# First feed-forward product over 128 rows, and half of the probability transposes in the score banks with scores issued one step ahead

### Which function is being tuned?

```python
# x: [4, 128, 64, 64]; each core has one image
x = x + L0_conv(gn(x))            # 7x7 local attention in 8 groups of 16 channels, softmax over 49 keys
t = to_tokens(x)                  # [4096, 128] per image
t = t + L1_attn(ln_t(t))
t = t + L1_ffn(ln_t(t))           # causal FFT convolution with 16 filters, M_phi and M_u products

def L1_attn(x):
    a = x.reshape(B, S, 16, 8) + theta
    cp = cumprod(cos(a), -1)
    attn = concat([cp[..., -1:], cp[..., 1:]], -1).reshape(B, S, E)
    x1 = layernorm(x + attn, gamma1, beta1)
    q = cos(phi) * cos(x1[..., :8])
    h = relu(q @ w1.T + b1)       # 8 inputs, 2048 hidden
    return layernorm(x1 + h @ w2.T + b2, gamma2, beta2)
```

### What does the change do?

The stacked operands `w1s` and `qT` of the first feed-forward product get 128 rows in place of 54, the rows from 54 on filled with zeros once by GpSimd. The four score banks become one tensor; the second part of each probability transpose goes to columns 256 to 511 of score banks 0 and 1 in place of `psT`, and waits until the scores there have been read. Scores of `u + 1` are issued in turn `u`, the values' product moves ahead of the second hidden tile and the second part of the transposes. ScalarE alternates exponentials and copies. All `pe_unread` of the loop go but those of `u == 0` (8 and 4 matmuls, in strips 0 to 2).

```diff
--- before.py
+++ after.py
@@ -361,7 +361,9 @@
         qstack = sb("st_qstack", [P, NPAIR, NST, NQB + 1], BF16)
         cell, power, one_cell, act_cell = sb("st_cell", [P, 1]), sb("st_power", [P, 1]), sb("st_one", [P, 1]), sb("st_act_cell", [P, 4])
         u_sb = keep["u"]
-        psS = [ctx.enter_context(nc.psum_tensor(f"st_psS{n}", [P, 512], F32)) for n in range(4)]
+        psS4 = ctx.enter_context(nc.psum_tensor("st_psS", [P, 4, 512], F32))
+        psS = [psS4[:, n] for n in range(4)]
+        turned = psS4[0:HALF, 0:2, TURN_COL:TURN_COL + 2 * P]
         psT = ctx.enter_context(nc.psum_tensor("st_psT", [P, 512], F32))
         psH = ctx.enter_context(nc.psum_tensor("st_psH", [P, 512], F32))
         psO = ctx.enter_context(nc.psum_tensor("st_psO", [P, 512], F32))
@@ -439,6 +441,7 @@
         def pe_keys(pe, i):
 
             wait(pe, "scores_read", 16 * i)
+            wait(pe, "pt_second", 8 * i)
             first = (KEPT if i else 0) * KCOLS
             half = (NX - first) // 2
             flat = pers["xpad"][:].rearrange("p h w -> p (h w)")[:, KCOLS * ROWS * i:KCOLS * ROWS * i + NX]
@@ -498,7 +501,7 @@
                         filters.pe_gmax(pe)
             if fin:
                 wait(pe, "tt_copied", i - 3)
-            wait(pe, "pt_second", 8 * i)
+            wait(pe, "pt_first", 8 * i)
             for y_ in range(ROWS):
                 mm = pe.matmul(psT[:, 64 * y_:64 * y_ + 64], pers["LA"][:, y_, :],
                                xn3[:, PAD + y_, PAD:PAD + WW], start=True, stop=True)
@@ -532,6 +535,7 @@
                 pe.wait_ge(S["v_copied"], 4 * (i + 1))
             else:
                 pe.wait_ge(S["scores_read"], 16 * i + 2 * u)
+                wait(pe, "pt_second", 8 * i + u - 2)
 
             for q in range(2):
                 col = PQ * (2 * r + q)
@@ -545,16 +549,16 @@
 
             pe.wait_ge(S["probs_ready"], 16 * i + 2 * u + part + 1)
             if part:
-                pe.wait_ge(S["pt_first"], 8 * i + u + 1)
+
+                pe.wait_ge(S["scores_read"], 16 * i + (2 * u + 5 if u < 6 else 16))
+            elif u:
+                pe.wait_ge(S["pt_first"], 8 * i + u)
             else:
-                if u:
-                    pe.wait_ge(S["pt_second"], 8 * i + u)
-                else:
-                    pe.wait_ge(S["xt_copied"], i + 1)
+                pe.wait_ge(S["xt_copied"], i + 1)
             for n in range(2):
                 for hf in range(2):
-                    mm = pe.transpose(psT[0:HALF, (2 * n + hf) * P:(2 * n + hf + 1) * P],
-                                      Pr[u % 2][:, 2 * part + n, HALF * hf:HALF * hf + HALF], pers["ident"][:])
+                    to = turned[:, n, hf * P:hf * P + P] if part else psT[0:HALF, (2 * n + hf) * P:(2 * n + hf + 1) * P]
+                    mm = pe.transpose(to, Pr[u % 2][:, 2 * part + n, HALF * hf:HALF * hf + HALF], pers["ident"][:])
             mm.then_inc(S[("turned_first", "turned_second")[part]], 1)
 
         def pe_values(pe, i, u):
@@ -578,9 +582,9 @@
 
             pe.wait_ge(S["t_chosen"], k + 1)
             if att:
-                pe.wait_ge(S["pt_second"], 8 * (k + 4))
+                pe.wait_ge(S["pt_first"], 8 * (k + 4))
             else:
-                pe.wait_ge(S["pt_second"], 8 * NSTRIP)
+                pe.wait_ge(S["pt_first"], 8 * NSTRIP)
                 wait(pe, "tt_copied", k)
             for r in range(NPAIR):
                 mm = pe.transpose(psT[0:EH, r * P:(r + 1) * P], chosen[k % 4][:, r, 0, :], pers["ident"][:])
@@ -615,6 +619,7 @@
             if f == 0:
                 pe.wait_ge(S["qt_copied"], k + 1)
                 pe.wait_ge(S["scores_read"], 16 * NSTRIP)
+                pe.wait_ge(S["pt_second"], 8 * NSTRIP)
             if k == C_ or f >= 4:
                 last = FT * k + f - 4
                 pe.wait_ge(S[("relu_even", "relu_odd")[f % 2]], last // 2 + 1)
@@ -641,40 +646,40 @@
         def pe_step(pe, i, att=True, mid=True, ffn=True, fin=True, more=True):
 
             pe_project(pe, i, ffn, fin)
+            pe_scores(pe, i, 0)
+            if i == 0:
+                pe.wait_ge(filters.S["phi_scaled"], 1)
             for u in range(10):
-                if att and u < 8:
-                    pe_scores(pe, i, u)
-                if i == 0 and u == 0:
-                    pe.wait_ge(filters.S["phi_scaled"], 1)
-                if att and not fin and u == 0:
+                if not fin and u == 0:
                     pe_unread(pe, i, u, 8)
-                if att and not fin and u == 1:
-                    pe_unread(pe, i, u, 4)
-                if att and 1 <= u <= 8:
+                if 1 <= u <= 8:
                     pe_turn(pe, i, u - 1, 0)
-                if att and not fin and 1 <= u <= (8 if i < 2 else 3):
-                    pe_unread(pe, i, u, 2)
                 if ffn and u < 8:
                     pe_hidden(pe, i - 2, u, 0)
-                if fin:
+                if fin and u == 0:
+                    for f in OUT_LATE[0]:
+                        pe_output(pe, i - 3, f)
+                if u < 7:
+                    pe_scores(pe, i, u + 1)
+                if not fin and u == 0:
+                    pe_unread(pe, i, u, 4)
+                if fin and u:
                     for f in OUT_LATE.get(u, ()):
                         pe_output(pe, i - 3, f)
                 if ffn:
                     for f in OUT_EARLY.get(u, ())[0:1]:
                         pe_output(pe, i - 2, f)
-                if att and 1 <= u <= 8:
-                    pe_turn(pe, i, u - 1, 1)
-                if att and not fin and 1 <= u <= (8 if i < 2 else 3):
-                    pe_unread(pe, i, u, 2)
+                if more and u == 9:
+                    pe_keys(pe, i + 1)
+                if u >= 2:
+                    pe_values(pe, i, u - 2)
                 if ffn and u < 8:
                     pe_hidden(pe, i - 2, u, 1)
+                if 1 <= u <= 8:
+                    pe_turn(pe, i, u - 1, 1)
                 if ffn:
                     for f in OUT_EARLY.get(u, ())[1:]:
                         pe_output(pe, i - 2, f)
-                if more and u == 9:
-                    pe_keys(pe, i + 1)
-                if att and u >= 2:
-                    pe_values(pe, i, u - 2)
                 if i == 0 and 1 <= u <= 4:
                     weights.pe_stack(pe, u - 1)
                 if i < 2:
@@ -737,28 +742,32 @@
             wait(act, "t0_ready", 4 * i)
             act.copy(xt[:].rearrange("p r c -> p (r c)"), psT[:]).then_inc(S["xt_copied"], 1)
 
-        def act_exp(act, i, u):
+        def act_exp(act, i, u, part):
 
             s = u % 2
-            wait(act, "turned_second", 8 * i + u - 1)
-            for part in range(2):
-                act.wait_ge(S["scores_read"], 16 * i + 2 * u + part + 1)
-                for j in (2 * part, 2 * part + 1):
-                    ins = act.activation(Pr[s][:, j, :], Sm[s][:, j, :], ACT.Exp, scale=-1.0, bias=nmax[s][:, j:j + 1])
-                ins.then_inc(S["probs_ready"], 1)
+            if part == 0:
+                wait(act, "turned_second", 8 * i + u - 1)
+            act.wait_ge(S["scores_read"], 16 * i + 2 * u + part + 1)
+            for j in (2 * part, 2 * part + 1):
+                ins = act.activation(Pr[s][:, j, :], Sm[s][:, j, :], ACT.Exp, scale=-1.0, bias=nmax[s][:, j:j + 1])
+            ins.then_inc(S["probs_ready"], 1)
 
         def act_pt(act, i, u, part):
 
             act.wait_ge(S[("turned_first", "turned_second")[part]], 8 * i + u + 1)
             if part == 0:
                 wait(act, "pv_done", 8 * i + u - 1)
-            act.copy(PT[u % 2][:, 4 * part:4 * part + 4, :].rearrange("p w c -> p (w c)"), psT[0:HALF, :])\
-                .then_inc(S[("pt_first", "pt_second")[part]], 1)
+            to = PT[u % 2][:, 4 * part:4 * part + 4, :]
+            if part:
+                ins = act.copy(to.rearrange("p (j w) c -> p j (w c)", j=2), turned)
+            else:
+                ins = act.copy(to.rearrange("p w c -> p (w c)"), psT[0:HALF, :])
+            ins.then_inc(S[("pt_first", "pt_second")[part]], 1)
 
         def act_qt(act, k):
 
             act.wait_ge(S["qt_ready"], k + 1)
-            act.copy(tok["qT"][:], psH[0:KST, :]).then_inc(S["qt_copied"], 1)
+            act.copy(tok["qT"][0:KST, :], psH[0:KST, :]).then_inc(S["qt_copied"], 1)
 
         def act_tt(act, k):
 
@@ -783,16 +792,18 @@
                 weights.act_w2(act)
             act_copies(act, i, ffn)
             for u in range(9):
+                if u < 8:
+                    act_exp(act, i, u, 0)
                 if u >= 1:
                     act_pt(act, i, u - 1, 0)
-                if ffn and u < 8:
-                    act_relu(act, i - 2, u, 0)
+                if u < 8:
+                    if ffn:
+                        act_relu(act, i - 2, u, 0)
+                    act_exp(act, i, u, 1)
+                    if ffn:
+                        act_relu(act, i - 2, u, 1)
```

(18 more changed lines are left out.)

### Where does the old version spend its time?

One profiled execution on the slowest core, in us unless ns is written; L12 is line 12 of the kernel. 1 busy time (PEld: TensorE's weight loads), 2 busy tenths in 40 slices (PEclk: granted clock), 3 DMA queues, 4 the chain that ended last, 5 costly groups with the idle time before them and its releaser, 6 DMA issues. The chain is left out here.

```text
span 891.9 us, 26046 instructions; the slowest of 8 cores (879.9 to 891.9 us)
## 1 busy us (share of the span) xinstructions
PE 784.5 (88%) x10320; PEld 649.1 (73%) x10320; DVE 628.0 (70%) x2160; ACT 510.4 (57%) x1210; POOL 498.2 (56%) x619
## 2 busy tenths in 40 slices
PE   1788999999999999999999999888989988998844
PEld 0556767678677786786877687578888888888744
DVE  5765565354664774666746777459999999999972
ACT  3474453673755637747467523267778777677630
POOL 4247533533456246274462132139999999999960
PEclk9998978899999999999999999989999999999986
DMA  7761300000001000010000211050000000000002
GB/s 165 166 180 29 40 2 13 1 3 13 2 3 31 1 22 12 2 31 2 7 15 3 55 24 36 19 161 8 9 8 12 10 7 12 11 8 8 14 9 51
DMA packets 43996, 26.85 MB, mean 30 GB/s; under 512 B 31236, under 2 KB 40596, under 8 KB 43284
## 3 DMA queue, kind: packets, MB, share of 16 engines
q1 hardware_dynamic: 40596, 24.27, 12.0%
q10 hardware_dynamic: 3280, 0.93, 0.6%
HBM read 18.31 MB, written 4.00 MB: 25 GB/s over the span
## 5 line engine op out<-in xcount | busy, mean ns | idle before, releaser
L2090 DVE SCALAR_TENSOR_TENSOR cm_A<-cm_ring,s_V,cm_A 128x256 f32<-128x256 f32 x336 | 159.8, 476 | 0.9 <-PE cm_ring L1939 0.2
L2090 DVE SCALAR_TENSOR_TENSOR cm_B<-cm_ring,s_V,cm_B 128x256 f32<-128x256 f32 x320 | 152.0, 475 | 0.0
L876 DVE CUSTOM_DVE_ANT_0 st_Sm<-st_psS,k_mask 128x196 f32<-128x196 f32 x256 | 76.9, 356 | 91.6 <-PE st_psS L539 76.8
L2146 POOL TENSOR_TENSOR cm_PA<-cm_PA,cm_ZA 128x512 f32<-128x512 f32 x80 | 102.1, 1277 | 46.3 <-ACT cm_ZB L2027 46.3
L637 PE MATMUL st_psF<-k_w2T,st_h 128*128 128x128 f32 x896 | 124.8, 285 | 0.0
L755 ACT COPY st_PT<-st_psT 98x512 f32<-98x512 f32 x128 | 74.8, 584 | 85.4 <-PE st_psT L556 85.1
L637 PEld LDWEIGHTS st_psF<-k_w2T,st_h 128*128 128x128 f32 x896 | 108.1, 192 | 15.9 <-issue 14.5
L1939 PE MATMUL cm_ring<-s_mhl,cm_X1hi 128*128 128x128 f16 (+1 forms) x1152 | 102.6, 218 | 14.8 <-DVE cm_B L2090 13.7
L1939 PE MATMUL cm_ring<-s_mhl,cm_X0hi 128*128 128x128 f16 (+1 forms) x1152 | 103.0, 219 | 12.1 <-DVE cm_B L2090 11.2
L2027 ACT ACTIVATE cm_ZA<-cm_ring,s_V 128x256 f32<-128x256 f32 x160 | 76.0, 475 | 48.4 <-PE cm_ring L1939 48.4
L1939 PEld LDWEIGHTS cm_ring<-s_mhl,cm_X1hi 128*128 128x128 f16 x1152 | 85.9, 98 | 23.5 <-DVE cm_B L2090 22.3
(11 more groups left out here) (354 smaller groups left out, 1572.1 us busy)
## 6 DMA issues: line engine op xcount, KB each, us to landing
pr_x<-in_x_dram SPq DMA_DIRECT2D x4, 512.0 KB, 8.0
st_strip<-in_x_dram SPq DMA_DIRECT2D x8, 256.0 KB, 3.0
st_h<-in_L_ffn_M_phi_plus_dram SPq DMA_DIRECT2D x16, 128.0 KB, 3.5
st_h<-n_L_ffn_M_phi_minus_dram SPq DMA_DIRECT2D x16, 128.0 KB, 3.7
s_f<-table_f SPq DMA_DIRECT2D x1, 2048.0 KB, 13.0
s_f2g<-table_f SPq DMA_DIRECT2D x1, 2048.0 KB, 12.3
s_yt<-cm_Yi SPq DMA_DIRECT2D x32, 64.0 KB
u_dram<-st_uhl SPq DMA_DIRECT2D x40, 32.0 KB
```

What stands on the lines that cost most here:

```text
L876: ins = v.tensor_tensor_reduce(Sm[s][:, j, :], psS[j][:, 0:KEYS], pers["mask"][:], -1.0, 3.0e38, ALU.add, ALU.min, nmax[s][:, j:j + 1])
L2090: v.scalar_tensor_tensor(out=sums(s), in0=term(z, i), scalar=value, in1=so_far, op0=ALU.mult, op1=ALU.add).then_inc(d_summed, 1)
L2146: pool.tensor_tensor(s[:], s[:], z[:], ALU.add).then_inc(p_summed, 1)
```

### How fast was the old version?

| | before |
|---|---|
| median of 3 runs | 890.37 us |
| profiled execution, slowest core (span) | 891.9 us |
| spans of the 8 cores | 879.9 to 891.9 us |
| TensorE matmul busy | 784.5 us, 88% |
| VectorE busy | 628.0 us, 70% |
| ScalarE busy | 510.4 us, 57% |
| GpSimd busy | 498.2 us, 56% |
| mean granted TensorE clock, slowest core | 0.961 |

### What happened to the run time?

Run time went up by 9.2%.

| | before | after |
|---|---|---|
| median | 890.17 us of 4 runs | 973.64 us of 4 runs (971.59 to 976.84) |
| ratio, 95% interval | | 1.092 (1.085 to 1.099) |
| profiled execution (time, span of the slowest core) | span 891.9 us | 976.84 us, span 974.9 us |
| mean granted TensorE clock, slowest core | 0.961 | 0.880 |

What follows compares the result with a forecast made beforehand. TensorE was taken as the limit in the strips, busy 57.99 of 60 us. The terms 17 + 4 + 7 + 3 - 15 gave 16 us saved, so 874 us, between 856 and 889 in 8 of 10 cases.

Steps and rivals of the forecast that it cites:

- The padding of the first product: 54-row product: about 0.09 us lost per row-height change; removing four of six per turn saves 17 us, the drain about 4.
- 7 us of waits saved: TensorE's waits ahead of transposes and hidden tiles, 8.5 us in five strips: 7 us saved over six strips.
- 3 us from fewer unread matmuls: Strips 0 to 2: unread matmuls go, but ScalarE comes next and the clock already falls, so only 3 us saved.
- The charge of 2.5 us a strip: Second transposes wait until VectorE has read scores issued some 2 us earlier: 2.5 us lost a strip, 15 in six.
- worst case: Waits cost 5 us in each of six strips, strips 0 to 2 run 5 us longer at half clock: 897 us; slower 0.09.

### Why was the prediction wrong?

I forecast 874 us, 16 us faster, and gave slower by over 0.5% a chance of 9%. The kernel took 973.64 us, from 890.17: 83 us slower. The main cause is VectorE's program order. TensorE's scores and the second part of its transposes now need VectorE's maxima earlier, but these maxima still stand behind 2 to 4 us of other VectorE work, which itself waits, in two of the three places for a TensorE product of the same turn. TensorE stands still 3.1, 3.2 and 2.5 us in three turns of a late strip, and after these waits its clock falls to half. With VectorE's maximum moved one turn ahead, and nothing else changed, the kernel took 872.88 us: 100.8 us less. All else of the change, ScalarE's new order too, is still in that kernel.

Point by point:

- **The padding of the first product, 17 us in the strips and 4 in the end of the feed-forward work.** Right in mechanism and nearly in size. The padding alone, in the kernel before, gave 870.35 us, 18.9 us less than the 889.26 measured beside it. I had counted 0.09 us at each change of row height, and 0.10 us was measured between the transposes and the hidden tile (0.53 to 0.43 us). The weight load that was held back in 61 places for 12.3 us before was held back in 5 for 1.5 us. But of the four sides of a turn's two hidden tiles only three gain: the values' product still starts 0.31 us behind the padded tile, and it was on this side that I had read 0.31 us as a loss by the row height. So a late strip gains 2.1 us (57.8 to 55.7), where I had 2.9, and the drain 6.4 (its 32 hidden tiles span 41.7 us, not 48.1), where I had 4.
- **7 us of waits saved, 3 us from fewer unread matmuls.** Not shown in the kernel's time. With VectorE's maximum ahead, all of the change together takes 872.88 us; the padding alone 870.35. The intervals of their ratios to before (0.972 to 0.988, 0.972 to 0.984) overlap. In the later strips a part of the 7 us is there: TensorE's waits ahead of scores, transposes and hidden tiles are 7.6 us in four strips (220 to 440 us) against 11.1 with the padding alone, 0.9 us a strip, and a strip takes 54.9 us against 55.7. Strip 0 takes it back, with 64.2 us against 57.2. And the former unread matmuls put back into the kernel with the maximum ahead gave 868.86 us, not more than without them, so nothing shows a gain from leaving them out.
- **The charge of 2.5 us a strip for transposes that wait until VectorE has read the next scores.** This is the step that failed. The wait was named and its reason too (VectorE's other work in pieces of up to 4 us), but it was sized as if once a strip and mostly hidden. The three waits are 3.06, 3.16 and 2.46 us in strip 4, 8.7 us in one strip. With 20 matmuls in whose result nobody reads put into each of them, so that the clock stays up while VectorE's order is as it was, a strip still takes 64.4 us against 54.9 with the maximum in its new place: 9.5 us. Over the kernel this is 933.05 - 872.88 = 60 us, where I had 15 (for six of the eight strips). I had written down what the transposes wait for, but had not followed VectorE's program to see that its output step waits for the values' product of the same turn (6.07 and 6.27 us of waiting in turns 3 and 5 of strip 5): the length of its own work was not the bound there, a round trip through TensorE was. In turn 2 it waited 3.16 us for GpSimd's cosine.
- **The clock was looked for in strips 0 to 2 only.** The forecast's worst case had half clock for 5 us more in the strips that lose their unread matmuls. It is the new waits that drop it, in the later strips too (their mean granted clock is 0.92, 0.88, 0.86 and 0.83 in strips 3 to 6): 0.53 from 401 to 407 us and 0.50 from 411 to 416, each behind a wait of 3 us, 1.00 from 392 to 396, ahead of the first; four transposes take 1.06 us in place of 0.60. With the waits filled by matmuls in whose result nobody reads, the kernel took 933.05 us and not 973.64: the lower clock cost about 40.6 us. The Trainium skill, "TensorE: Matmul & The Clock Gate", section "Part 1: The HAM clock gate (the "warmup" mystery)", says that the throttled state is the default and that activity releases it; the filled waits agree. Putting the former unread matmuls of strips 0 to 2 back into the changed kernel moved nothing (972.59 us in one run).
- **The worst case, 897 us,** had the same waits at 5 us a strip and 5 us of half clock in strips 0 to 2. It was 77 us short, since both the lateness (9.5 us a strip) and the clock in the later strips (up to 71.8 - 64.4 = 7.4 us more) exceed it.

In steps from one kernel to the next: -18.9 (padding) + 2.5 (rest of the reordering, within the noise) + 60.2 (VectorE's lateness) + 40.6 (clock) = 84.4 us. That these give the 84.4 us between 889.26 and 973.64 proves nothing, as each is the difference of two neighbours in one row of kernels. The split between the last two is rough. The filling has a cost of its own (strip 2 waited 5.4 us in all, its filling takes 9.4), which counts as lateness here; the clock of strip 0 is 0.65 in the kernel with the maximum ahead; and with each kernel set against the before measured beside it (890.17 and 887.66) the clock's part is 38 us.

Moving the second transposes of the changed kernel back to their old bank, with the scores still one turn ahead, gave 941.54 us. So it wasn't the bank alone: the scores then waited for VectorE (16.2 us in 200), since a product issued half a turn earlier needs its bank read half a turn earlier.

Why a wait at all, when scores take columns 0 to 195 and transposes 256 to 511 of a bank? The Trainium skill, "PSUM — Partial Sum Buffer", section "PSUM bank collisions raise a hardware error", tells to guard PSUM by bank and quadrant and not by address. No run here took the guard away.

### What carries over to other kernels?

When a stage is moved ahead on one engine, move what releases its buffers ahead on the engine that reads them, in the same change: for each new wait, go back through the reader's program to the last thing that it waits for itself, and see whether that comes from the engine that is to wait. Price a new wait of TensorE twice, once for its length and once for the matmuls after it at half clock; here the second was roughly two thirds of the first. And put a matmul of fewer rows between full ones at full height with zeros, if its operand tiles are used often enough to pay for clearing them once.

### What did the runs show of the hardware?

- A matmul with 54 contraction rows among matmuls of 128 costs about 0.10 us on each side of it (0.53 against 0.43 us ahead, 0.32 against 0.22 behind). Its weight load starts with its own matmul (350.18 and 350.19 us) and not ahead of it (351.07 and 351.18 with 128 rows). Filling it up to 128 rows gave 18.9 us of 889. I had expected this, but not the 0.31 us from a hidden tile of either height to the values' product. That product has 98 contraction rows and 64 output rows; which of the two costs the time no run separates.
- After an idle stretch of 3.1 us TensorE's granted clock was 0.53 for the next 6 us, at nearly full activity (5.86 of 6 us busy), after one of 3.2 us 0.50 for the next 5 (4.92 of 5 busy). Twenty filling matmuls in place of the idle time kept it at 1.00 (320 to 380 us).
- With these waits filled TensorE was 57.97 of 60 us busy at full clock, in a kernel 5% slower than the one before the change, in which it was 57.99 of 60 us busy.
